# The last token tile's expert output in two halves of 256 columns, with the orders of all engines laid anew

**Profiler page.** One profiled execution on the slowest core, in us unless ns is written; L12 is line 12 of the kernel. 1 busy time (PEld: TensorE's weight loads), 2 busy tenths in 40 slices (PEclk: granted clock), 3 DMA queues, 4 the chain that ended last, 5 costly groups with the idle time before them and its releaser, 6 DMA issues.

```text
span 469.1 us, 7281 instructions; the slowest of 8 cores (467.2 to 469.1 us)
## 1 busy us (share of the span) xinstructions
PE 455.0 (97%) x2717; PEld 178.4 (38%) x2717; DVE 403.6 (86%) x523; ACT 286.1 (61%) x398; POOL 171.9 (37%) x178
## 2 busy tenths in 40 slices
PE   5799999999999999999999999999999999999997
PEld 2333333443345333344344333334344431224543
DVE  3889998999998979898998987899999999986642
ACT  2686769986145647997225737898306379971461
POOL 0439762156342650203724460302726040211132
PEclk9999999999999999999999999999999999999999
DMA  8873962302450022001445013000442000000003
GB/s 219 228 213 85 233 170 58 67 1 51 102 142 1 1 92 89 2 0 29 103 100 131 0 69 112 2 1 4 100 104 62 3 1 2 23 2 0 24 2 133
DMA packets 30403, 32.43 MB, mean 69 GB/s; under 512 B 5472, under 2 KB 22048, under 8 KB 30368
## 3 DMA queue, kind: packets, MB, share of 16 engines
q1 hardware_dynamic: 30368, 31.96, 26.4%
HBM read 15.10 MB, written 4.19 MB: 41 GB/s over the span
## 4 chain that ended last, share of the span: by engine, by line
PE 88%; DVE 4%; ACT 4%; DMA 1%; POOL 1%; issue 1%; SPq 0%; DVEq 0%; ACTq 0%; POOLq 0%
PE work L1203 12%; PE scores L1291 12%; PE work L1306 12%; PE work L1204 11%; PE work L1205 11%; PE scores L1203 6%; PE scores L1205 5%; PE scores L1204 5%; PE work L1326 3%; PE work L1347 3%; PE scores L1347 2%; DMA x_buf<-x 1%; PE work L1252 1%; PE work L1384 1%; DVE maxima L1118 1%
## 5 line engine op out<-in xcount | busy, mean ns | idle before, releaser
L888 ACT ACTIVATE shared<-scores 128x1024 f32<-128x1024 f32 x96 | 95.5, 1030 | 19.3 <-PE scores L1291 18.3
L1118 DVE TENSOR_REDUCE maxima<-scores 128x2 f32<-128x1024 f32 x67 | 80.2, 1217 | 9.8 <-PE scores L1347 8.8
L535 DVE TENSOR_TENSOR shared<-shared 128x2048 f32<-128x2048 f32 x32 | 73.5, 2298 | 1.9 <-ACT shared L888 1.2
L1118 DVE TENSOR_REDUCE maxima<-work 128x2 f32<-128x1024 f32 x61 | 72.9, 1217 | 1.3 <-PE scores L1347 1.0
L757 POOL TENSOR_TENSOR o_lo<-o_buf,o_hi 128x512 f16<-128x512 f32 x16 | 28.3, 1771 | 117.1 <-ACT o_hi L857 117.1
L1291 PE MATMUL scores<-q_stack,k_stack 97*128 97x512 f16 x256 | 70.3, 381 | 0.6 <-ACT shared L888 0.3
L682 POOL TENSOR_TENSOR ln_tmp<-ln_tmp,minus_half 128x2 f32<-128x2 f32 (+1 forms) x30 | 17.2, 573 | 84.3 <-DVE ln_tmp L1013 82.9
L1306 PE MATMUL work<-shared,v_buf 128*32 128x512 f32 x384 | 48.0, 600 | 0.0
L836 ACT ACTIVATE xn<-x_buf,ln_tmp 128x512 f32<-128x512 f32 x28 | 22.0, 813 | 38.7 <-POOL ln_tmp L682 30.5
L1291 PEld LDWEIGHTS scores<-q_stack,k_stack 97*128 97x128 f16 x256 | 20.1, 97 | 49.8 <-ACT shared L888 20.0
L535 DVE TENSOR_TENSOR shared<-shared,ctx_buf 128x2048 f32<-128x2048 f32 x15 | 35.7, 2382 | 0.9
(11 more groups left out here) (245 smaller groups left out, 996.1 us busy)
## 6 DMA issues: line engine op xcount, KB each, us to landing
q_stack<-q_hi SPq DMA_DIRECT2D x64, 64.0 KB, 2.1
k_stack<-k_hi SPq DMA_DIRECT2D x64, 64.0 KB, 2.0
out<-x_buf SPq DMA_DIRECT2D x16, 256.0 KB, 2.1
ctx_buf<-ctx SPq DMA_DIRECT2D x3, 1024.0 KB, 7.5
x_buf<-x SPq DMA_DIRECT2D x3, 1024.0 KB, 6.4
shared<-w_t SPq DMA_DIRECT2D x2, 1024.0 KB, 7.8
q_stack<-q_lo SPq DMA_DIRECT2D x32, 64.0 KB, 2.0
k_stack<-k_lo SPq DMA_DIRECT2D x32, 64.0 KB, 2.0
```

The lines of the kernel that those rows point to most:

```text
L535: engine.tensor_tensor(prob_sum[:, heads, :], before[:, heads, :], probs[s % RING][:, heads, :], ALU.add).then_inc(sums.sem, 1)
L888: act.activation(probs[s % RING][:, 2 * pr:2 * pr + 2, :], pairs[bank_of[i, "S", unit] // 2][:, :, :], ACT.Exp, scale=EXP_SCALE).then_inc( ...
L1118: dve.tensor_reduce(maxima[:, HT * g + 2 * pr:HT * g + 2 * pr + 2, qt], pairs[bank_of[i, "B", n] // 2][:, :, :], AX_X, ALU.max)\
```

**Starting point.**

| | before |
|---|---|
| times of three runs | 470.94, 495.68, 496.23 us |
| profiled execution, its own time | 470.84 us |
| span of its slowest core | 469.1 us |
| spans of the eight cores | 467.2 to 469.1 us |
| TensorE (PE) busy | 455.0 us (97%), 2717 matmuls |
| VectorE (DVE) busy | 403.6 us (86%) |
| ScalarE (ACT) busy | 286.1 us (61%) |
| GpSimd (POOL) busy | 171.9 us (37%) |
| chain that ended last | PE 88%, DVE 4%, ACT 4%, DMA 1%, POOL 1% |

**Computes.**

```python
x = x + xattn(layernorm(x), ctx)      # q from x; k, v from ctx; softmax(q k / sqrt(32)) v; @ Wo.T + bo
n = layernorm(x)
logits = n @ Wg.T + bg
top_gates, top_idx = top_k(logits, 2); top_gates = softmax(top_gates)
h = gelu(einsum('nd,erd->enr', n, W1), approximate=False)
eout = 2.0 * einsum('enr,edr->ned', h, W2)
out = x + sum over the two chosen experts of gate * eout[chosen]
```

**Change tried.** The last batch element's last token tile is formed in two halves of 256 columns, the first into the bank of the order (`W2_3h@7`), the second into the bank that `W2_0` had. Each half has its own addition on VectorE and its own store. The unit strings of every stage and every engine are new; PROLOGUE and TensorE's LAST are shown. The matmuls on zeros at the start write to bank 4 and no longer to bank 3. Nothing else is changed; the numbers of other matmuls, sums and copies stay.

```diff
     LN_STEPS = 8
     BUSY_BEFORE = (8, 6, 5, 5)
     BETWEEN_TILES = 3
+    BUSY_BANK = 4
...
         PROLOGUE = {
             "PE": (
-                "XT0@6 XT1@0 XT2@5 XT3@2 K0h@4 K0 Q0h@7 Q0 Q1h@6 B@4 B@2 B@0 Q1 K1h@7 B@2 B@4 K1 Q2h@0 B@2 B@4 "
-                "K2h@1 K2 B@2 B@4 Q2 B@2 Q3h@7 B@4 K3h@6 B@2 K3 B@4 B@0 Q3 B@4 V0h@3 B@0 V0 B@0 V1h@5 B@0 B@2 V1 "
-                "B@0 V2h@6 B@2 B@0 B@4 V2 V3h@7 B@0 B@2 MT0@6 V3 B@4 B@0 BO0@6 "),
+                "XT0@2 XT1@0 XT2@3 XT3@5 K0h@6 K0 Q0h@3 Q0 Q1h@2 B@6 B@0 B@4 K1h@3 K1 B@0 B@6 Q1 K2h@5 B@6 B@0 "
+                "K2 Q2h@4 B@0 Q2 B@0 B@2 K3h@7 K3 B@2 B@0 V0h@6 B@4 B@2 V0 V1h@0 V1 B@2 B@4 B@6 Q3h@1 Q3 B@4 B@2 "
+                "V2h@0 V2 B@4 B@2 B@6 V3h@1 V3 B@4 MT0@3 B@6 B@2 BO0@0 B@2 B@4 B@6 "),
             "ACT": (
-                "CT0 CT1 CT2 XT0 CT3 SK0 XT1 SQ0 XT2 SK1 XT3 SQ1 K0 SK2 Q0 SQ2 SK3 Q1 SQ3 K1 SH0 SW0 SH1 Q2 K2 "
-                "SH2 Q3 SW1 K3 SM0 V0 V1 SW2 SH3 V2 SW3 MT0 CN0 CN1 CN2 V3 CN3 "),
+                "CT0 CT1 XT0 CT2 SK0 CT3 XT1 XT2 SQ0 XT3 SK1 SQ1 K0 SK2 Q0 SQ2 SK3 K1 SH0 Q1 SQ3 SW0 K2 Q2 K3 "
+                "SH1 SW1 V0 SH2 SW2 V1 Q3 SH3 V2 SM0 CN0 MT0 CN1 CN2 V3 CN3 SW3 "),
             "DVE": (
-                "CT0 ST MO IV NM0 NM1 CT1 NM2 NM3 SK0 XT0 XT1 XT2 SQ0 XT3 SB K0 Q0 B B B B B K1 B B Q1 B B B Q2 "
-                "K2 B B B B B B K3 B Q3 B B B SM0 "),
+                "ST MO IV NM0 NM1 CT0 CT1 NM2 SK0 NM3 XT0 SQ0 XT1 SB XT2 XT3 K0 Q0 B B B B B K1 B B Q1 B K2 B B "
+                "Q2 B B B K3 B B B B B B Q3 B B NG0 SM0 B B B B BO0 B B B B B "),
             "POOL": (
-                "IV CT2 CT3 SK1 SQ1 SK2 SQ2 SK3 SQ3 SW0 SW1 SW2 SW3 CN0 CN1 "),
+                "IV CT2 CT3 SK1 SQ1 SK2 SQ2 SK3 SQ3 SW0 SW1 SW2 CN0 CN1 CN2 CN3 SW3 "),
             "SP": (
-                "FC0 FX0 FX1 FX2 FX3 FC1 FI FK0 FK1 FC2 FC3 FB0 FQ0 FQ1 FK2 FB1 FH FE FK3 FQ2 FW_0 FV FQ3 FW_1 "
-                "FL FO FG FW_2 QS0 FW_3 "),
+                "FX0 FX1 FX2 FX3 FK0 FC0 FC1 FI FB0 FC2 FC3 FQ0 FB1 FQ1 FK1 FL FK2 FV FK3 FQ2 FQ3 FW_0 FE FH FG "
+                "FW_1 FW_2 FW_3 FO "),
         }
...
         LAST = {
             "PE": (
-                "S B'@2 S B'@0 S S B'@2 S B'@0 S P0 S S P1 S S P2 S S MT1'@1 P3 S S DEN0 S P4 S P5 S S P6 S S P7 "
-                "S S DEN1 P8 S S P9 S S P10 S S W2_1h'@0 S P11 DEN2 S P12 S S P13 P14 P15 DEN3 OP0@4 OP1@1 PO0 "
-                "PO1 OP2@2 PO2 OP3@5 PO3 W2_1' T0@1 W2_2h'@2 T1@3 W2_3h'@5 W2_2' T2@6 T3@3 W2_3' LG0@7 W1_0h@1 "
-                "W1_0 W1_1h@4 W1_1 GT0@6 W1_2h@7 GB0@6 GB1@3 GB2@5 GB3@4 W1_3h@2 W1_2 W1_3 W2_0h@0 W2_1h@2 "
-                "W2_2h@6 W2_0 W2_1 W2_2 W2_3h@5 W2_3 "),
+                "S B'@0 S B'@2 S B'@0 S B'@2 S B'@0 S S P0 S S P1 S S P2 S P3 S S MT1'@2 DEN0 P4 S S P5 S S P6 S "
+                "S P7 S S DEN1 S S P8 P9 S S W2_1h'@0 S S W2_1' S S P10 DEN2 P11 S S P12 P13 P14 DEN3 P15 OP0@1 "
+                "OP1@2 PO0 PO1 OP2@4 PO2 OP3@1 PO3 W2_2h'@0 T0@7 T1@5 W2_3h'@3 W2_2' T2@2 T3@1 W2_3' LG0@0 "
+                "W1_0h@5 W1_0 W1_1h@1 W1_1 GT0@4 W1_2h@2 GB0@4 GB1@6 GB2@0 GB3@5 W1_2 W1_3h@7 W1_3 W2_0h@2 "
+                "W2_1h@1 W2_2h@0 W2_0 W2_1 W2_2 W2_3h@7 W2_3 "),
...
         def experts_of(i, n):
             return (late_out if i == B - 2 else expert_out)[:, n % 2, :]
 
+        last_columns = (slice(0, D // 2), slice(D // 2, D))
         x_tiles = x.rearrange("b (t p) d -> b p t d", p=P)
         ctx_tiles = ctx.rearrange("b (t p) q -> b p t q", p=P)
         out_tiles = out.rearrange("b (t p) d -> b t p d", p=P)
...
                     store(i, n)
 
             def store(b, n):
+                if (b, n) == (B - 1, TT - 1):
+                    for half, part in enumerate(last_columns):
+                        sp.wait_ge(last_ready.sem, n + 1 + half)
+                        sp.dma_start(out_tiles[b, n][:, part], x_buf[b % 2][:, n, part]).then_inc(out_stored.sem, DMA)
+                    return
                 if b == B - 1:
                     sp.wait_ge(last_ready.sem, n + 1)
                 else:
...
 
             for i, kind, n in sp_order:
                 unit(i, kind, n)
-            sp.wait_ge(out_stored.sem, out_stored.at(B, 0))
+            sp.wait_ge(out_stored.sem, out_stored.at(B, 0) + DMA)
 
 
         @block.gpsimd
...
                     dve.wait_ge(x1T_hi_s.sem, x1T_hi_s.at(i, n + 1))
                     dve.tensor_tensor(xT_lo[:, :, cols], bank[:, :].rearrange("p (t c) -> p t c", t=DT),
                                       xT_hi[:, :, cols], ALU.subtract).then_inc(x1T_lo_s.sem, 1)
-                if kind == "W2":
+                if kind == "W2" and (i, n) == (B - 1, TT - 1):
+                    for half, part in enumerate(last_columns):
+                        dve.wait_ge(last_halves_ps.sem, half + 1)
+                        bank = work[bank_of[i, "W2", 0 if half else n]]
+                        dve.scalar_tensor_tensor(out=x_buf[par][:, n, part], in0=bank[:, part], scalar=SCALING * UNW,
+                                                 in1=x_buf[par][:, n, part], op0=ALU.mult, op1=ALU.add)\
+                           .then_inc(last_ready.sem, 1)
+                elif kind == "W2":
 
                     dve.wait_ge(w2_ps.sem, w2_ps.at(i, n + 1))
                     dve.scalar_tensor_tensor(out=x_buf[par][:, n, :], in0=bank[:, :], scalar=SCALING * UNW,
...
             def expert_outputs(b, kind, n, bank):
                 cols = slice(P * n, P * n + P)
 
+                if (b, n) == (B - 1, TT - 1):
+                    part = last_columns[kind[-1] != "h"]
+                    pe.wait_ge(gh_lo_s.sem, gh_lo_s.at(b, DT))
+                    if kind[-1] != "h":
+
+                        bank = work[bank_of[b, "W2", 0]]
+                        pe.wait_ge(last_ready.sem, 1)
+                    three(bank[:, part], lambda t: gated_of(b)[0][:, t, cols], lambda t: gated_of(b)[1][:, t, cols],
+                          lambda t: w_hi["2"][:, t, part], lambda t: w_lo["2"][:, t, part], range(DT))\
+                        .then_inc(last_halves_ps.sem, 1)
+                    return
                 pe.wait_ge(gh_lo_s.sem, gh_lo_s.at(b, DT // 2 if kind[-1] == "h" else DT))
                 halves(b, kind, n, w2_ps, bank[:, :], lambda t: gated_of(b)[0][:, t, cols],
                        lambda t: gated_of(b)[1][:, t, cols], lambda t: w_hi["2"][:, t, :], lambda t: w_lo["2"][:, t, :])
...
             def keep_busy(matmuls):
 
                 for _ in range(matmuls):
-                    pe.matmul(den[:, :], zeros[:, 0:P], zeros, start=True, stop=True)
+                    pe.matmul(work[BUSY_BANK], zeros[:, 0:P], zeros, start=True, stop=True)
 
             pe.wait_ge(zeros_set.sem, 1)
             pe.wait_ge(first_x_in[0].sem, DMA)
```

More of the change, by code:

```diff
@@ L292, in xattn_moe_kernel @@
         last_ready = count("last_ready", 0)
+        last_halves_ps = count("last_halves_ps", 0)
         bank_read = {"XT": xT_lo_s, "Q": q_lo_s, "K": k_lo_s, "V": v_ready,
@@ L323, in xattn_moe_kernel @@
             "PE": (
[3 rows of a table removed]
[3 rows of a table added]
             "ACT": (
-                "X X X X X X X X X K0 X X CO0 X K1 X MT1' X X X NM0 NM1 K2 XT0 NM2 X CO1 XT1 X X X K3 X X NM3 X "
-                "XT2 X XT3 OH0 X X CO2 X X Q0 X OH1 Q1 X X X OH2 Q2 Q3 "),
+                "X X X X K0 X X K1 X X X CO0 X NM0 X MT1' NM1 X X XT0 X NM2 X K2 X XT1 X NM3 X CO1 X XT2 X XT3 "
+                "K3 X X X X X X X OH0 Q0 X Q1 X OH1 X CO2 Q2 X X OH2 Q3 "),
             "DVE": (
-                "NG0' B' B' B' B' B' B' B' BO0' B' B' B' B' B' AA1 ST AA2 AA3 MO NG1' K0 DEN0 K1 AA5 XT0 K2 AA6 "
-                "AA7 XT1 K3 AA9 AA10 XT2 XT3 DEN1 AA11 Q0 AA13 Q1 DEN2 AA14 AA15 Q2 Q3 "),
+                "ST AA1 MO K0 B' B' K1 NG1' AA2 AA3 XT0 AA5 AA6 XT1 K2 AA7 XT2 DEN0 XT3 K3 AA9 DEN1 AA10 AA11 Q0 "
+                "AA13 Q1 DEN2 AA14 Q2 AA15 Q3 "),
             "POOL": (
-                "CN2' CN3' IV BZ0 BO0 OL0 BO1 BZ1 BZ2 OL1 BO2 OL2 BZ3 BO3 "),
+                "BZ0 IV OL0 OL1 BO0 BO1 OL2 BZ1 BO2 BZ2 BZ3 BO3 "),
             "SP": (
-                "LC' KS0' MT0' LX' QS1' KS1' MT1' KS0 LX QS0 KS1 QS1 "),
+                "LC' QS0' LX KS0' MT0' LX' KS1' QS1' MT1' KS0 KS1 QS0 QS1 "),
         }
@@ L339, in xattn_moe_kernel @@
             "PE": (
[3 rows of a table removed]
[3 rows of a table added]
             "ACT": (
-                "X X X X X X X K0 X K1 X X X CO0 X X K2 X MT1' NM0 X X X XT0 X NM1 CO1 X X K3 XT1 NM2 X NM3 X X "
-                "X XT2 XT3 X X X X Q0 X OH0 X Q1 X X Q2 CO2 OH1 Q3 OH2 "),
+                "X X X X K0 X X K1 X X X X X K2 MT1' X CO0 X X X NM0 X XT0 K3 NM1 NM2 X XT1 X NM3 CO1 X X XT2 "
+                "XT3 X X X OH0 Q0 X X X X X Q1 OH1 X CO2 X Q2 X X Q3 OH2 "),
             "DVE": (
-                "B' B' B' B' B' B' B' B' B' B' B' B' AA1 AA2 K0 ST MO AA3 K1 NG1' K2 AA5 AA6 XT0 DEN0 AA7 K3 XT1 "
-                "AA9 DEN1 XT2 XT3 AA10 AA11 Q0 AA13 Q1 AA14 AA15 DEN2 Q2 Q3 "),
```

(40 more changed lines are left out.)

**Forecast.** TensorE was taken to bound the kernel nearly everywhere, busy 455.0 of 469.1 us. Gains of 0.8 (start), 0.4 (middle) and 0.5 (end), 1.7 us off 470.8, were given as 469.2 us, range 466.3 to 472.0.

**Effect.** The kernel needs nearly the same time, 0.46% less.

Nine executions each, before and after: with all cores at the full granted clock the new kernel took 469.07 to 469.31 us, the kernel before 470.94 to 471.62. The ratio is 0.9954 with a 95% interval of 0.9942 to 0.9967: 0.46% less, or 2.2 us, within 2% and beyond the noise. The other executions of both took 493.66 to 496.23 us, with some cores at a mean granted clock of 0.94, and from here on cores are compared only with cores at the same granted clock.

The account below looks back on a forecast made before the run.

Parts of the forecast that it names:

- The end: After the last matmul: the last addition halves to about 0.4 us and its store carries half the bytes, 0.5 us gained.
- TensorE neither gains nor loses in the last tile: Last tile: twenty-four matmuls of half the columns stream the same columns, so TensorE gains nothing.
- The danger named: Last tile: 24 matmuls of 0.11 us don't hide as many weight loads, at 0.05 us each 1.2 us lost.
- The start: Chain from x's arrival to the first query projection at 21.89 us: 0.8 us gained by issuing x tiles first.
- The bytes in front of x: Start: 256 KB less go ahead of the x tiles, worth up to 1.2 us at 221 GB/s.
- VectorE's place for the context: Start: VectorE's first context subtraction falls inside the chain, estimated at 0.7 us, part of which may hide under the transposes.
- A new order of the same matmuls can give back only gaps: TensorE, whole kernel: busy 455.0 of 469.1 us, so reordering can give back only idle gaps, 14.1 us in all.
- the middle term of 0.4: Middle of the kernel, all touched by the new orders: 0.4 us of TensorE's gaps expected back.
- The way to the other side: Bare weight loads, 1.2 us, and TensorE waiting some 3 us for VectorE make 475 us; slower by over 2%: chance 0.03.

**Why the prediction was right in its sum and wrong in one of its steps.**

The kernel was predicted at 469.2 us (466.3 to 472.0) and its executions with all cores at full granted clock took 469.07 to 469.31 us, against 470.94 to 471.62 for the kernel before, a ratio of 0.9954 (0.9942 to 0.9967). The gain was put together of three terms, 0.5 us at the end, 0.8 at the start and 0.4 in the middle; 470.8 less their sum of 1.7 is 469.1, not 469.2. In time of the slowest core the gain was 2.2 us, in the mean span of the cores, by which the terms are measured here, 1.6.

The main cause of the measured 1.6 us (mean span of the eight cores, 468.25 to 466.64) is threefold, and no part dominates: 0.58 us from the halved last addition and store, 0.36 from an earlier start of the projections, and about 0.65 net from TensorE's new order. In the records that order does the same work in 1.71 us less of steps between matmuls and gives 1.15 back in waits. Some 0.9 us of the 1.71 is waiting that the kernel before had behind matmuls and that its record counts as busy; from start to start the work got 0.8 us shorter and the waiting 0.24 longer, by estimate.

**The end, predicted 0.5, measured 0.58: right.** The last addition went from 0.69 to 0.42 us, and the rest of the gain is the smaller store behind it. With the halves alone and every order as before, the cores at full clock spanned 468.30 instead of 468.82 us, and the stretch from the last addition's start to the end was 2.61 instead of 3.19 us. So this term needs nothing of the orders.

**TensorE neither gains nor loses in the last tile: right.** In the halved tile 24 matmuls of 256 columns follow each other by 0.11 us, where 12 of 512 did by 0.22. The danger named, 0.05 us for each weight load that is no longer hidden, didn't appear.

**The start, predicted 0.8, measured 0.36 in the mean of the cores: the mechanism right, the size about double.** The 0.8 was read from the slowest core alone, and between the slowest cores of the two profiles it came out like that (21.89 to 21.07 us). The mean start of the first query projection moved from 20.78 to 20.42 us only. The bytes in front of x are worth less than 1.2 us: the last statistics of x began 0.81 us earlier in the mean (7.92 for 8.73). VectorE then lost that again and more: its new list has one more context subtraction and the low part of a key weight between its first and its last normalisation, which ended 0.44 us later than before (17.13 for 16.69). The query projection still starts earlier, because it now follows the key projection without the 0.6 us of waiting that it had. That VectorE's place for the context is part of the matter was right, and more so than said: with the x tiles loaded first in the old kernel and no list changed, VectorE waited 8.84 us for the context, TensorE starved until its granted clock fell to 0.66, and the cores spanned 473.5 us or more. With one context entry each of VectorE's and ScalarE's lists moved behind the first work on x as well, the same load order brought 0.47 us on cores at full clock (467.92 for 468.39, with errors of 0.10 and 0.09).

**"A new order of the same matmuls can give back only gaps": wrong, and this is the step that failed.** It led to the middle term of 0.4, which is near the measured 0.65 by luck. The recorded waits of TensorE didn't shrink from the first query projection on, they grew from 3.10 to 4.25 us. What shrank is time counted as busy: the steps between matmuls, from 440.77 to 439.06 us. Two things are in it. One is the order itself, about 0.8 us. Between projections (tiles of 128 rows) a step is 0.216 us, from a projection to a row maximum (32 rows) 0.317, and back 0.318; so a visit to one unit of row maxima (two such matmuls that run at once, put between projections) costs 0.42 us, 0.20 for the two changes and 0.22 for the unit's columns, a second unit on other rows is free, and a third costs 0.22 again. The new lists make 69 such visits and not 70, with 11 third units and not 14. The other is waiting that isn't recorded as idle, about 0.9 us: in four visits of the kernel before the second unit came 0.4 to 0.5 us late, in the one looked at because VectorE had not yet emptied its banks. Ten visits added to the old kernel, with all else the same, made it 4.8 us slower on cores at equal clock (ratio 1.0113, 1.0097 to 1.0129), or 0.48 us for each, of which the steps read above explain 0.42, so the cost of a visit is shown and not only argued. How the 1.71 us of this change divide is read from the records, step by step, and not shown by a run of its own.

**Where the rest of that gain went.** The new lists ask for inputs at other times. The key projection at the head of the first attention stage waited 0.6 us for GpSimd's low part of the context, and a maxima unit 0.4 us for VectorE. The stretch of the second batch element became 0.40 us longer without longer waits (0.16 us recorded for 0.20): its order has 16 visits to maxima units instead of 15. With the new lists for the prologue and the first attention alone, TensorE's recorded steps were 1.33 us shorter and its waits 1.58 us longer, 0.46 of them in stages whose lists were unchanged; its cores at full clock spanned 468.23 us for 468.82. How the net gain splits among the stages stays open below some 0.3 us, which is what a stretch with unchanged orders moved between runs.

**The way to the other side**, waits of 3 us for VectorE and 1.2 us of bare weight loads: neither appeared. The recorded waits grew by 1.15 us in all.

**What to carry to other kernels.**

On an engine that is 97% busy, look at the steps between the starts of its instructions, and not at its idle time alone. Changes of tile shape and the first 0.16 us of a wait sit inside busy time, and standing small tiles next to each other, in pairs that run side by side, is worth 0.42 us for each visit saved here. Splitting the last output tile pays by what lies behind the last matmul (half an addition, half a store) and cost nothing here, where a matmul of 256 columns took 0.11 us and a weight load was shown 0.10 us long. A load moved forward can be a loss until the lists of the engines that use it are moved too, 5 to 7 us here; check what stands first in each list.

**What the runs showed of the hardware that was not expected.**

- The step from a score matmul (97 rows) to a projection is 0.216 us, as between projections, so this change of shape costs nothing. To a value matmul (128 rows, 32 columns, f32) it is 0.31. Value matmuls start four at a time, and the next four 0.41 to 0.43 us behind them; from the last of four back to a score matmul it is 0.53. So these changes cost about 0.10 us each, as those to and from row maxima do.
- Two maxima units whose tiles lie in different rows start within 0.01 us of each other and are shown equally long. The Trainium skill, TensorE: Matmul & The Clock Gate, section Part 3: Packing small matmuls — row/col tiling, describes such tiles as running at once; the trace agrees, as a visit of two units is no longer than a visit of one (0.64 us for 0.63).
- The mean granted clock came in small steps on one chip: cores of the kernel before spanned 468.39 us at 1.00, 471.04 at 0.994 and 473.90 at 0.988. A difference of 0.5 us could be read there only between cores at the same step. The mean hides where the clock was lower: a core of 0.988 in the run with the moved lists read 0.95 between 180 and 240 us, 0.94 between 290 and 340, and 1.00 elsewhere. With all new orders and the last tile whole, a core of 0.939 read 0.81 or 0.82 between 20 and 180 us and 1.00 after it, with TensorE as busy as before.
